# Gated graph layer: two additions leave GpSimd, the last scaling leaves VectorE, and ScalarE's step gets another order

### What is the reference?

```python
msg_e = nodes[edge_src] @ W_msg.T + b_msg
messages = segment_sum(msg_e, edge_dst, num_segments=n_nodes)
msg = messages + mean(nodes, axis=0)
i_r, i_z, i_n = split(msg @ w_ih.T + b_ih, 3)
h_r, h_z, h_n = split(nodes @ w_hh.T + b_hh, 3)
r = sigmoid(i_r + h_r)
z = sigmoid(i_z + h_z)
n = tanh(i_n + r * h_n)
h_next = (1.0 - z) * n + z * nodes
out = ln_gamma * (h_next - mu) * rsqrt(var + eps) + ln_beta + messages
...
x = layernorm(x + out)
```

### What was edited?

Five things change in the gated layer. GpSimd no longer adds the block's own rows to its message; VectorE does, earlier in the order of blocks. GpSimd no longer adds `beta`; instead TensorE puts `beta` into PSUM ahead of the message product, as three bfloat16 parts summed by a product with ones, and `beta` is taken from the column of node means that goes into the gates. VectorE's last scaling (`finish`) goes to ScalarE, as four activations on the block nine steps back. ScalarE's step has another order: `scale_own` of the next block comes after the sigmoids and the message copy, and the normalising and the last scaling come at the end. Both still work on the blocks seven and nine steps back.

```diff
-    "own_ready": (L1, CV1),
+    "own_ready": (CV1,),
...
-        bias_parts = sb("bias_parts", [P, 5, A, D], BF16)
+        bias_parts = sb("bias_parts", [P, 6, A, D], BF16)
...
GpSimd, dense_gru:
-                j = k.back(3)
-                if j.exists():
-
-                    after(pool, "message", L1, j)
-                    after(pool, "residual", L1, j.back(R))
-                    pool.tensor_tensor(extra[:, j.slot, :], own[:, j.slot, :], scaled[:, j.s3, :],
-                                       ALU.add).then_inc(stage["own_message"], 1)
-                    after(pool, "own_message", L1, j)
-                    pool.tensor_tensor(v3(extra[:, j.slot, :]), v3(extra[:, j.slot, :]), each(beta_),
-                                       ALU.add).then_inc(stage["own_ready"], 1)
...
TensorE, dense_gru:
                     after(pe, "message", L1, j.back(1))
+                    nc.tensor.matmul(bank[2][:, :], ones_b[:, :], bias_parts[:, BIAS[L1][0], :, :].rearrange("p a d -> p (a d)"),
+                                     start=True, stop=False, skip_group_check=True)
                     for a in range(A):
                         last = nc.tensor.matmul(sub(bank[2], a), sub(gT[:, j.s3, :], a), weights_T[:, 0, :],
-                                                start=True, stop=True)
+                                                start=False, stop=True, skip_group_check=True)
...
ScalarE, dense_gru:
-                j = k.back(7)
-                if j.exists():
-
-                    after(act, "shifted1", L1, j)
-                    after(act, "state_out", L1, j)
-                    after(act, "result", L1, j.back(S))
-                    room = j.back(-PAIR[L1][0]).slot
-                    for a in range(A):
-                        last = nc.scalar.activation(sub(res[:, j.s3, :], a), sub(state[:, j.s3, :], a), ACT.Identity,
-                                                    bias=nb_1[:, j.slot, a:a + 1], scale=pow_out[:, room, a:a + 1])
-                    last.then_inc(stage["normed1"], 1)
-                if k.back(-1).exists():
-                    scale_own(k.back(-1))
                 j = k.back(3)
...
                     nc.scalar.copy(u[:, j.s3, :], bank[3][:, :]).then_inc(stage["msg_out"], 1)
+                if k.back(-1).exists():
+                    scale_own(k.back(-1))
+                j = k.back(7)
+                if j.exists():
+
+                    after(act, "shifted1", L1, j)
+                    after(act, "state_out", L1, j)
+                    after(act, "result", L1, j.back(S))
+                    room = j.back(-PAIR[L1][0]).slot
+                    for a in range(A):
+                        last = nc.scalar.activation(sub(res[:, j.s3, :], a), sub(state[:, j.s3, :], a), ACT.Identity,
+                                                    bias=nb_1[:, j.slot, a:a + 1], scale=pow_out[:, room, a:a + 1])
+                    last.then_inc(stage["normed1"], 1)
+                j = k.back(9)
+                if j.exists():
+
+                    after(act, "shifted", L1, j)
+                    after_stores(act, L1, j.back(S))
+                    room = j.back(-PAIR[L1][1]).slot
+                    for a in range(A):
+                        last = nc.scalar.activation(sub(result_of(L1, j), a), sub(res[:, j.s3, :], a), ACT.Identity,
+                                                    bias=nb[:, j.slot, a:a + 1], scale=pow_out[:, room, A + a:A + a + 1])
+                    last.then_inc(stage["result"], 1)
...
VectorE, dense_gru:
+                j = k.back(2)
+                if j.exists():
+
+                    after(dve, "message", L1, j)
+                    after_loads(dve, L1, j)
+                    after(dve, "residual", L1, j.back(R))
+                    V.tensor_tensor(extra[:, j.slot, :], own[:, j.slot, :], scaled[:, j.s3, :],
+                                    ALU.add).then_inc(stage["own_message"], 1)
...
-                    after(dve, "own_ready", L1, j)
+                    after(dve, "own_message", L1, j)
...
-                if end.exists():
-                    finish(L1, end)
...
-                    V.tensor_copy(mean_col[:, :], bank[1][:, 0:1]).then_inc(s_mean, 1)
+                    V.tensor_tensor(mean_col[:, :], bank[1][:, 0:1], beta_col[:, :], ALU.subtract).then_inc(s_mean, 1)
```

More of the change, by code:

```diff
@@ L162, in build @@
         mean_col = sb("mean_col", [P, 1])
-        BIAS = {L0: (0, bl_), L2: (1, bself_), CV1: (2, bc1_), CV2: (3, bc2_), CV3: (4, bc3_)}
+        beta_col = sb("beta_col", [P, 1])
+        BIAS = {L0: (0, bl_), L2: (1, bself_), CV1: (2, bc1_), CV2: (3, bc2_), CV3: (4, bc3_), L1: (5, beta_)}
         own_n = sb("own_n", [P, COLS])
@@ L451, in _ @@
                 sp.dma_start(gate_b[:, 1, :], b_hh.rearrange("(g p) -> p g", p=P)).then_inc(s_weights, 16)
+                sp.dma_start(beta_col[:, :], beta.rearrange("(g p) -> p g", p=P)).then_inc(s_weights, 16)
             sp.wait_ge(s_zero_tile, 1)
@@ L575, in _ @@
             pool.wait_ge(s_const, 1)
-            pool.wait_ge(s_weights, 16 * 22)
+            pool.wait_ge(s_weights, 16 * 23)
             pool.wait_ge(s_weights_out, 1)
@@ L735, in _ @@
             nc.tensor.transpose(bank[7][0:1, 0:P], row_n[:, 0:1], ident[:, :]).then_inc(s_row_turned, 1)
-            pe.wait_ge(s_weights, 16 * 22)
+            pe.wait_ge(s_weights, 16 * 23)
             for i in range(9):
```

### What did one profiled run look like?

The page is one execution under the profiler, slowest core; times in us unless marked ns, Lnnn a source line. Parts: engine busy times, 40 slices in busy tenths (PEclk is TensorE's granted clock), DMA queues, the critical chain, the costliest instruction groups (busy, mean ns, idle before and its releaser), DMA issues.

```text
span 4242.9 us, 101987 instructions
## 1 busy us (share of the span) xinstructions
PE 3315.4 (78%) x21790; PEld 2641.4 (62%) x21790; DVE 3794.9 (89%) x15635; ACT 2491.6 (59%) x8018; POOL 2826.4 (67%) x2918
## 2 busy tenths in 40 slices
PE   7569579999798888888884999966775777667765
PEld 2234279999655555555553888856665777566665
DVE  8988879999599999999996999868887799899999
ACT  8669557777465555555553555556665777633332
POOL 4000067777488888888875667678887888665654
PEclk9889889999899999999997999979897999898888
DMA  9300145555322222222213666567776899777775
GB/s 362 148 1 0 13 141 166 168 166 167 101 70 86 81 78 81 84 78 81 84 48 98 195 197 197 175 188 245 239 236 210 263 297 294 243 236 219 224 217 173
DMA packets 368988, 673.61 MB, mean 159 GB/s; under 512 B 66028, under 2 KB 70118, under 8 KB 368754
## 3 DMA queue, kind: packets, MB, share of 16 engines
q1 hardware_dynamic: 329746, 593.07, 42.8%
q0 software_dynamic: 39008, 78.21, 7.5%
HBM read 438.49 MB, written 232.57 MB: 158 GB/s over the span
## 4 chain that ended last, share of the span: by engine, by line
DVE 32%; PE 28%; issue 16%; POOL 14%; ACT 4%; DMA 3%; DVEq 2%; POOLq 0%; SPq 0%; ACTq 0%
POOL rows_in L647 7%; DVE arena L1576 6%; POOL pow_out L668 6%; DVE bn L1487 5%; PE bank L871 4%; PE bank L869 4%; ACT arena L1057 3%; PE bank L749 3%; DVE nb L1508 2%; PE bank L851 2%; PE bank L848 2%; PE bank L843 2%; DVE arena L1694 2%; DVE arena L1479 2%; DVE mv L1494 2%
## 5 line engine op out<-in xcount | busy, mean ns | idle before, releaser
L668 POOL TENSOR_TENSOR pow_out<-pow_in,powers 128x4 f32<-128x4 f32 (+1 forms) x592 | 858.4, 1450 | 541.2 <-DVE pow_in L1503 495.6
L647 POOL DMA_INDIRECT rows_in<-y,idx_now x588 | 637.6, 1084 | 143.5 <-issue 108.4
L1048 ACT ACTIVATE arena<-bank,scale_all 128x128 f32<-128x128 f32 x1960 | 560.3, 371 | 284.3 <-PE bank L832 279.2
L832 PE MATMUL bank<-rows_in,arena 128*128 128x128 f32 x3920 | 572.4, 293 | 141.2 <-DMA rows_in<-y,idx_now 107.4
L832 PEld LDWEIGHTS bank<-rows_in,arena 128*128 128x128 f32 x3920 | 518.2, 206 | 170.6 <-issue 168.9
L1057 ACT COPY arena<-bank 128x512 f32<-128x512 f32 x490 | 293.4, 599 | 368.6 <-PE bank L851 368.0
L1576 DVE TENSOR_SCALAR arena<-arena,pow_out,nb 128x128 f32<-128x128 f32 x1176 | 485.2, 478 | 0.1
L871 PE MATMUL bank<-straight,arena 128*128 128x128 f32 x3136 | 482.3, 284 | 0.0
L647 POOL DMA_INDIRECT rows_in<-x,idx_now x392 | 407.0, 1038 | 97.2 <-issue 94.4
L1487 DVE BATCH_NORM_STATS2 bn<-arena 128x6 f32<-128x128 f32 x1960 | 422.9, 276 | 40.3 <-ACT arena L1077 39.5
L871 PEld LDWEIGHTS bank<-straight,arena 128*128 128x128 f32 x3136 | 451.2, 201 | 11.7
(11 more groups left out here) (306 smaller groups left out, 8962.8 us busy)
## 6 DMA issues: line engine op xcount, KB each, us to landing
arena<-y SPq DMA_DIRECT2D x388, 256.0 KB
arena<-spill_even SPq DMA_DIRECT2D x294, 256.0 KB
arena<-spill_odd SPq DMA_DIRECT2D x294, 256.0 KB
y<-arena SPq DMA_DIRECT2D x291, 256.0 KB
x<-arena SPq DMA_DIRECT2D x194, 256.0 KB
arena<-x SPq DMA_DIRECT2D x194, 256.0 KB
spill_even<-arena SPq DMA_DIRECT2D x1, 25344.0 KB, 71.6
spill_odd<-arena SPq DMA_DIRECT2D x1, 25344.0 KB, 138.2
```

What stands on the lines that cost most here:

```text
L647: pool.indirect_dma_start(rows_in[:, k.slot, t, :], None, SOURCE[ph], bass.IndirectOffsetOnAxis(ap=idx_now[:, k.slot, t:t + 1], axis=0)).t ...
L668: pool.tensor_tensor(pow_out[:, j.slot, lo:hi], pow_in[:, j.slot, lo:hi], exponents[:, lo:hi], ALU.pow).then_inc(stage["powered"], 1)
L832: last = nc.tensor.matmul(sub(sum_bank(ph, k), a), hot_of(k, a // 2)[:, a % 2 * P:(a % 2 + 1) * P], rows_in[:, k.slot, a // 2, :], start=T ...
L1048: last = nc.scalar.activation(sub(u[:, k.s3, :], a), sub(sum_bank(ph, k), a), ACT.Copy, scale=scale_col(SCALE[ph][0], k, a))
```

### How long did it take before?

| what | before |
|---|---|
| time, median of 3 | 4242.94 us (4240.16 to 4245.75) |
| profiled execution, its own time | 4244.7 us |
| its span | 4242.9 us |
| mean granted TensorE clock of the span | 0.924 |
| 1300 to 2200 us: VectorE (DVE) busy | 893.91 us |
| TensorE (PE) busy | 774.82 us |
| GpSimd (POOL) busy | 770.28 us |
| ScalarE (ACT) busy | 527.64 us |
| mean granted clock in it | 0.95 |
| 1716.5 to 1719.8 us: granted clock | 0.50 |
| 1719.8 to 1726.5 us: granted clock | 1.00 |

### What was predicted before the run?

A closed loop of TensorE and ScalarE was to bound the gated layer: 8.87 + 2.40 + 0.2 gives 11.5 us, plus 0.5 is 12.0 against 11.39; 0.6 in 98 blocks, 59 us slower. Expected 4300 us, between 4250 and 4350.

### Faster or slower?

The edit cost 5.2% of the run time.

| | before | after |
|---|---|---|
| time, median | 4241.55 us (4239.94 to 4245.75, 4 runs) | 4462.92 us (4458.4 to 4465.71, 4 runs) |
| ratio, 95% interval | | 1.0519 (1.0501 to 1.0538) |
| span of the profiled execution | 4242.9 us | 4456.7 us |
| gated layer | 1171.2 us | 1302.9 us |
| third layer | 489.6 us | 492.6 us |

The change made the kernel 5.2% slower. A half-clock spell is a stretch in which the granted clock is 0.50, the lower of TensorE's two levels (1.2 of 2.4 GHz). A layer's length is taken here from GpSimd's first gather of the edges left over (L609 before, L611 after) to that of the next layer. The gated layer lost 131.7 us. Another 83.4 us were lost in the last two convolutions, CV2 and CV3, whose code the change does not touch.

The account below looks back on a forecast made before the run.

Parts of the forecast that it names:

- The closed loop: Gated layer: TensorE's next block waits for its last gate product, then sigmoid, copy and scaling; 11.5 us a block at full clock.
- The clock: Gated layer: 0.5 us a block added because some blocks ran partly at half the granted clock, giving 12.0 us.
- The later layers: Layers after the gated one: the change acts in the gated layer alone, so no time was added for them.
- The other side: Gated layer: TensorE hides the tail, VectorE's relief of about 1.2 us a block comes through: 4125 us; faster 0.13.

### Why the prediction named the direction and missed the size

The measured 5.2% loss, 221 us, has one main cause and one by-product. The main cause is the new place of one step on ScalarE, the scaling of the next block's own rows behind the second sigmoid and the message copy. With that step alone put back ahead of them, the gated layer fell from 1302.9 to 1010.0 us and the kernel took 4160.28 us, 87.6 us less than the kernel before in the same runs. The by-product is where VectorE's later loops lie in its program; it cost 83.4 us. With the gated layer's 131.7 us that makes 215.1 us, against 213.8 between the two profiled spans.

**The closed loop: right.** The prediction said that TensorE's next block would now wait for a chain that starts at its own last gate product: sigmoid, copy, scaling. It priced a block at full clock at 11.5 us, with an estimate of 0.2 us for the added bias product, which takes 0.21 us up to the next product's start. Blocks of 11.5 us are in the trace after, and with TensorE's idle time filled by products that nobody uses the blocks take 11.52 us. Reordering ScalarE in the kernel before, with no work moved between engines, already added 107.2 us to the gated layer, with the same 2.03 us of waiting a block. So it is the order, not the work that moved.

**The clock: the failed term.** The prediction added 0.5 us a block for blocks that run partly at half the granted clock, the average of the kernel before, and so came to 12.0 us and a loss of 59 us. The term measured 1.3 us: the steady blocks take 12.8 us on average instead of 11.5, and the layer lost 131.7 us. A block with a half-clock spell costs TensorE about 1.7 us more in either kernel; the number of such blocks was wrong. Between 1300 and 2200 us they are 23 of 78 before and 52 of 70 after; in the whole layer there are 28 spells before and 71 after.

The trace before shows why its average could not be carried over. There too TensorE idles about 2 us for the scaled rows in most blocks, as here, where the clock falls to 0.50 at 1716.5 us:

```profile
1715.53 0.66 PE L904 MATMUL bank<-ident,arena 128*128 128x128 f32 x4 [2.03 <-ACT arena L1105]
```

But VectorE sets the pace. The spell eats into TensorE's next wait, which is 0.59 us at 1727.12 instead of about 2, and the block still takes 11.59 us. No spell in the stretch follows so short a wait: all 23 lie in blocks with a wait of 1.9 to 2.2 us. After the change TensorE's own loop sets the pace: the wait is 2.0 to 2.2 us in all 71 blocks of the stretch, behind a spell too, and a spell lengthens its block from 11.5 to 13.2 us. With the idle time filled, the spells in the steady part vanish, the granted clock goes from 0.89 to 1.00, and the layer takes 1183.0 us, 119.9 less. So of the 292.9 us that the order costs, 119.9 are half clock and 173.0 (1183.0 - 1010.0) the loop at full clock. Against the kernel before only 11.8 us of the 173.0 show, since the rest cancels the 161.2 us (1171.2 - 1010.0) that the other changes would have saved. Why a wait of 2 us brings a spell in some blocks and not in others stays open.

The Trainium skill, "TensorE: Matmul & The Clock Gate", section "A second HAM failure mode: psum-queue depth-cycling", tells of a kernel whose short idle times between groups of products make the clock swing between its two levels and cost throughput; the trace agrees, with 71 spells, and two once the idle time is filled.

**The later layers: a term left at nothing.** The prediction said that the change acts in the gated layer alone and gave no reason. The second and the third convolution of the last layer lost 62.5 and 20.9 us. VectorE's program is 100 instructions shorter after the change, by a count of the program, so its unchanged loops lie elsewhere. In the second convolution the instruction packets rose from 13 to 56, and VectorE stood still, with nothing in the profile that it waited for, for 46.4 us ahead of its addition of the block's own rows, nearly all of it in nine stalls that came once in a turn of its loop. One hundred one-element memsets ahead of that layer's program put the loops back in their place: 417.3 and 545.8 us, 12 packets in the second convolution, and 4373.52 us in all. What in the position makes the loop reload was not tried; nor why the third convolution stalls less at the same number of packets (58). The Trainium skill, "CRC Debugging", section "Comparing the Two Runs", names queue 14 as the one that refills the engines' instructions; that is the queue whose packets rose here.

**The other side.** The prediction's strongest counter-case was that TensorE would hide the tail and VectorE's relief, about 1.2 us a block, would come through at 4125 us. It needs the scaling ahead of the sigmoids. With it there, blocks take 9.7 us on average and the gated layer is 161.2 us shorter than before, 1.6 us a block; the kernel then takes 4160.28 us even with the stalls of the later layers in it. The relief of VectorE was real, and the order hid it.

### What carries over to other kernels?

When a step on a feeding engine is moved, look for the engine that it releases. Here the step came to stand behind the last product of that same engine, so the tail was added to every block: 173.0 us of longer blocks at full clock, and 119.9 us more because TensorE ran partly at half clock behind the idle time. An average taken where another engine sets the pace, like the half-clock share here, is to be counted anew when the pace passes to the engine that it slows. After an edit that changes an engine's instruction count, compare the untouched stages too: idle time without a releaser, once in a turn of a loop, with more instruction packets, came here from where the code lies, and a few padding instructions tested it.

### What did the hardware show that was not expected?

Half-clock spells came behind idle times of about 2 us, once in a block: in one block the transposes and edge sums behind the idle time take 3.9 us at a granted clock of 0.56. Adding 1.7 us of useless products a block made the kernel faster by 2.8% by the two medians (4337.36 against 4462.92 us). A shift of VectorE's code by 100 instructions cost 83.4 us in loops that did not change.
